# Local attention: score products on the 64 rows of one head, in pairs

## The diff under test

The scores of an even and an odd group (the same tile, the same pairs of heads) are issued together, at every second u. Within the two groups the products alternate between rows 0 to 63 with the first group's bank and rows 64 to 127 with the second group's bank. Keys are kept once, copied without the multiplication; the input `upper` isn't loaded.

```diff
-        KT2 = [carve(qk_cols, 4 * NT * P, [P, 4, NT * P]), carve(o_cols, NT * INNER, [P, 4, NT * P])]
+        KT2 = carve(qk_cols, 4 * NT * P, [P, 4, NT * P])
...
-                        if u + LAG2 < len(LOCAL):
-                            t, g = LOCAL[u + LAG2]
+                        if u % 2 == 0 and u + LAG2 < len(LOCAL):
+                            n2 = u + LAG2
+                            t, g = LOCAL[n2]
                             if g == 0:
                                 pe.wait_ge(qkT_ready, due(qkT_ready, it, l * 2 * NT + 2 * t + 1))
-                            b = take(("s2", l, u + LAG2), (e2_ready, l * len(LOCAL) + u + LAG2))
-                            par, heads, tiles = local_groups(t)[g]
+                            heads, tiles = local_groups(t)[g][1:]
                             w = P * len(tiles)
                             for i, h in enumerate(heads):
-                                last = mm(b[:, i * w:(i + 1) * w], QT2[:, h // 2, t * P:(t + 1) * P],
-                                          KT2[par][:, h // 2, tiles[0] * P:tiles[0] * P + w], start=True, stop=True)
-                            last.then_inc(full_of(("s2", l, u + LAG2)), 1)
+                                for par in range(2):
+                                    key = ("s2", l, n2 + par)
+                                    b = take(key, (e2_ready, l * len(LOCAL) + n2 + par)) if i == 0 else bank_of(key)
+                                    rows = slice(HD2 * par, HD2 * par + HD2)
+                                    last = mm(b[:, i * w:(i + 1) * w], QT2[rows, h // 2, t * P:(t + 1) * P],
+                                              KT2[rows, h // 2, tiles[0] * P:tiles[0] * P + w], start=True, stop=True)
+                                    if i == len(heads) - 1:
+                                        last.then_inc(full_of(key), 1)
...
-                        for par in range(2):
-                            last = f(KT2[par][:, :, t * P:(t + 1) * P], b[:, :].rearrange("p (h t) -> p h t", h=4), ACT.Copy, scale=W["upper"][:, par:par + 1])
-                        last.then_inc(qkT_ready, 1)
+                        copy(KT2[:, :, t * P:(t + 1) * P], b[:, :].rearrange("p (h t) -> p h t", h=4)).then_inc(qkT_ready, 1)
```

More of the change, by code:

```diff
@@ L117, in bass_cross_local_conv_mix_kernel @@
         weight("head_rows", [P, HK], a["head_rows"])
-        weight("upper", [P, 2], a["upper"])
         rot = weight("rot", [P, 2, 4, HD2], a["rot"])
```

## The computation

```python
# B, N, DIM = 32, 256, 256; DEPTH = 2, HEADS = 8, DIM_HEAD = 64, WINDOW = 128
q, k, v = jnp.split(shift_token(x) @ wqkv, 3, axis=-1)      # INNER = 512 each, then to heads
q, k = rotary_xpos(l2norm(q) * qs, l2norm(k) * ksc)
# local_attention: each window of 128 queries sees its own window of keys and the one before
sim = jnp.einsum('bhwid,bhwjd->bhwij', bq, bk)
sim = jnp.where(mask, -jnp.finfo(sim.dtype).max, sim)
attn = jax.nn.softmax(sim, axis=-1)
out = jnp.einsum('bhwij,bhwjd->bhwid', attn, bv)
```

## Where the time went without the edit

| | us | share of the span |
|---|---|---|
| median of 3 runs | 7104.59 | |
| profiled execution's own time | 7110.73 | |
| its span | 7108.9 | |
| PE busy | 6362.3 | 89% |
| DVE busy | 4155.8 | 58% |
| ACT busy | 3235.8 | 46% |
| POOL (GpSimd) busy | 2252.5 | 32% |

### Profiler output for the unedited kernel

How to read it: one execution, slowest core, us unless ns; L and a number is a source line. 1 busy time by engine, 2 the same in 40 slices (tenths; PEclk the granted TensorE clock), 3 DMA queues, 4 the chain that set the end, 5 groups by cost and what they waited for, 6 DMA issues and landing times.

```text
span 7108.9 us, 120267 instructions
## 1 busy us (share of the span) xinstructions
PE 6362.3 (89%) x38430; PEld 4932.2 (69%) x38430; DVE 4155.8 (58%) x11007; ACT 3235.8 (46%) x8480; POOL 2252.5 (32%) x2723
## 2 busy tenths in 40 slices
PE   6699898998989899898998989899898998989899
PEld 3477676776867677676776767677676776767677
DVE  4465566556565565566556565555566556555555
ACT  1244445344453544445354453544445354444544
POOL 0124243143422324243142423324243142423324
PEclk7799999999999999999999999999999999999999
DMA  3001010010100101010010200101010010200101
GB/s 112 7 7 44 7 33 25 7 50 1 48 10 19 38 7 44 7 36 22 7 50 1 49 8 22 35 7 44 7 38 19 7 50 1 50 7 23 34 7 46
DMA packets 313140, 184.46 MB, mean 26 GB/s; under 512 B 15252, under 2 KB 310164, under 8 KB 312468
## 3 DMA queue, kind: packets, MB, share of 16 engines
q1 hardware_dynamic: 312468, 176.08, 9.6%
HBM read 165.52 MB, written 10.52 MB: 25 GB/s over the span
## 4 chain that ended last, share of the span: by engine, by line
PE 45%; issue 35%; DVE 11%; POOL 6%; ACT 3%; POOLq 0%; DVEq 0%; ACTq 0%; SPq 0%; DMA 0%
PE bank L740 12%; PE bank L470 5%; PE bank L481 4%; PE bank L705 4%; POOL e_cols L1541 2%; PE bank L751 2%; PE bank L673 2%; PE bank L769 2%; DVE h_cols L1303 2%; PE bank L645 2%; PE bank L592 2%; PE bank L624 2%; DVE ss L1290 1%; DVE o_cols L1312 1%; PE bank L744 1%
## 5 line engine op out<-in xcount | busy, mean ns | idle before, releaser
L740 PEld LDWEIGHTS bank<-qk_cols,o_cols 128*128 128x128 f32 x8192 | 955.5, 191 | 163.8 <-issue 162.1
L740 PE MATMUL bank<-qk_cols,o_cols 128*128 128x129 f32 x8192 | 1041.7, 280 | 6.6 <-DVE mx L1452 6.5
L854 ACT ACTIVATE e_cols<-e_cols,mx 128x256 f32<-128x256 f32 (+1 forms) x2048 | 860.4, 478 | 241.0 <-DVE mx L1217 227.8
L1576 POOL TENSOR_TENSOR o_cols<-h_cols 128x256 f32<-128x256 f32 x1024 | 622.9, 630 | 734.5 <-DVE h_cols L1403 638.0
L1532 POOL TENSOR_TENSOR rstd<-rstd,half 128x2 f32<-128x2 f32 x160 | 112.2, 701 | 2314.0 <-DVE rstd L1169 2314.0
L1556 POOL TENSOR_TENSOR h_cols<-h_cols,rotl 128x256 f32<-128x256 f32 x512 | 545.8, 1086 | 800.5 <-DVE h_cols L1303 800.5
L1442 DVE TENSOR_TENSOR e_cols<-bank,third 128x512 f32<-128x512 f32 x512 | 353.9, 691 | 627.2 <-ACT third L965 625.8
L470 PE MATMUL bank<-w_qkv,F 128*128 128x512 f32 x1536 | 685.4, 596 | 37.3 <-DVE h_cols L1303 26.3
L862 ACT COPY e_cols<-bank 128x512 f32<-128x512 f32 (+1 forms) x1024 | 593.7, 580 | 133.4 <-PE bank L631 106.9
L481 PE MATMUL bank<-F,w_w 128*128 128x256 f32 x2816 | 621.0, 379 | 23.3 <-DVE F L1202 23.3
L481 PEld LDWEIGHTS bank<-F,w_w 128*128 128x128 f32 x2816 | 527.1, 189 | 102.6 <-ACT F L845 30.0
(11 more groups left out here) (235 smaller groups left out, 12026.9 us busy)
## 6 DMA issues: line engine op xcount, KB each, us to landing
qk_cols<-tap_rows SPq DMA_DIRECT2D x512, 260.0 KB, 3.4
xin<-in_x SPq DMA_DIRECT2D x17, 512.0 KB, 3.5
out<-y SPq DMA_DIRECT2D x16, 512.0 KB
w_qkv<-in_L_ffn_wqkv SPq DMA_DIRECT2D x2, 1536.0 KB, 9.9
w_w<-in_w1p SPq DMA_DIRECT2D x2, 1408.0 KB, 13.7
ctxT<-in_ctxT SPq DMA_DIRECT2D x16, 154.0 KB, 3.4
tap_rows<-F SPq DMA_DIRECT2D x4, 514.0 KB, 8.4
w_w<-in_w2p SPq DMA_DIRECT2D x2, 768.0 KB, 11.7
```

Source lines behind the costliest of these rows:

```text
L740: last = mm(b[:, lo:lo + P + 1], S4[:, (u + 1) % DR, n, jt, :], band[:, (u + 1) % BR, n, jt:jt + P + 1][:, ::-1], start=j == 0 and jt == 0 ...
L854: last = f(e, e, ACT.Exp, bias=mx[:, u % ER, g:g + 1], scale=sign)
L1576: g.tensor_tensor(S4[:, u % DR, n], after, middle, op)
```

## Expected

The prediction took TensorE to bound the body of the local stage. Its terms, 100 + 7 + 10 - 25 - 10 = 82 us saved, gave 7022 us, 8 times in 10 between 6975 and 7080 us.

## Measured

New time over old: 1.0207, so slower.

The kernel after takes 7252.34 us (median of four runs, 7237.4 to 7266.65) against 7104.43 us for the kernel before: 1.0207 times its time, 95% interval 1.0186 to 1.0228. It is 148 us slower.

The account below looks back on a forecast made before the run.

Parts of the forecast that it names:

- The score products overlap: In local stages, 64-row products of an odd-tile pair overlap, saving 0.78 us a pair, four pairs a stage: 100 us.
- a floor in the load of the stationary operand: For even tiles, this load limits the saving to at most 0.22 us a pair; 7 us counted in all.
- The first odd-tile pair of a stage is mostly lost, 25 us: At each local stage's start PE waits for DVE and ACT anyway, so this pair's 25 us are mostly lost.
- Pairing costs 10 us: In local stages, scores of two groups arrive together and leave a shorter lead for softmax: some 10 us more.
- One key copy less gives 10 us: At each local stage's start, ACT dropping a 0.69 us copy per tile saves about 0.3 us: 10 us.
- The other side that it named: 64-row products don't overlap and two groups delay the transposes, 0.5 us a stage: 7120 us; chance of slower 0.05.

## Afterwards

### Why the prediction was wrong

The prediction was 7022 us, 82 us faster; the kernel came out 148 us slower. A stage below is the local attention of one layer in one step, 32 in all. Its scores come in twelve groups, 0 to 11, of which the change issues two together as a pair.

Step by step:

- **The score products overlap: right, and undersized.** The prediction took four 256-column products of a pair at 1.06 us instead of 1.84, from 32-row products in the second round, and that was measured. For the 128-column products of an even tile it saw a floor in the load of the stationary operand and counted 0.11 us a pair; measured was 1.16 us for the pair instead of 1.90, so 0.74. Against a kernel with the same paired order over 128 rows and two key copies, the stages of the changed kernel are 4.64 us shorter at full clock, 148 us in all, where 107 us had been summed for the products and 10 for the copy.
- **The first odd-tile pair of a stage is mostly lost, 25 us: not seen.** In the same comparison the stretch from the start of the stage to the transposes of group 2 is 2.66 us shorter at full clock. It holds one even and two odd pairs, which save 2.30 us.
- **Pairing costs 10 us: this step failed.** The prediction had thought of a shorter lead for softmax, not of the banks and of the order of DVE's program. With pairs over full rows the kernel took 7251.23 us at nearly the clock of before (0.944), 149 us more. TensorE's idle time is 2.63 us a stage more. At the start of a stage, the scores that used to fill the wait for the exponentials are issued ahead of it (0.83 us more idle time). In mid-stage, groups 6 and 7 need the banks of groups 4 and 5 together (1.46 us, where the kernel before has none). DVE frees these late: ahead of them in its program stands the division of the outputs of tile 0, which waits 3.32 us for products with the values. In the kernel before it waits there as long (3.50 us), but hardly anything hangs on it, because group 7 is issued one round later and into another bank.
- **The clock wasn't in the sum at all: the largest term.** The prediction took full clock in the body as given. Products on 64 rows, issued one group at a time with no added wait, took 7218.11 us; the same kernel with these products over 128 rows took 7104.99 us, and the only difference is the rows. With 64 rows three stages ran at a granted clock of 0.50 for most of their length, one of them for 46 us in which TensorE was busy without a gap, and there the clock returned only in the 128-row output projection. Over 128 rows it fell too but was always back within a few us.
- **One key copy less gives 10 us: right in the stage, not seen in the total.** With one copy, single groups and 128 rows, a stage is 0.31 us shorter at full clock, 10 us in all. The kernel is at 1.0005 times before, as the lower clock took 19 us more outside the local stages.
- **The other side that it named** (products that don't overlap, transposes delayed, 7120 us) is not what happened.

The main cause is the two together. The mid-stage wait that pairing brings is followed by a fall of the clock to 0.50 in 25 of the 32 stages, and with score products on 64 rows it stays there for up to 20.5 us in which TensorE is busy all the time. With pairs over 128 rows it was back within a few us. In the 32 local stages the lower clock takes 198 us more than before; at full clock they would be 37 us shorter (148 us won, mostly by the overlap, and 111 us lost, mostly in waits). The rest of the span is 17 us shorter.

Without its partner each of the two still had a price of its own: pairs over full rows took 7251.23 us, with little lost to the clock in the stages but without the overlap, and single groups on 64 rows took 7218.11 us. In the changed kernel itself, the second fall was prevented in two ways. With DVE dividing the outputs of tile 0 one softmax later, so that the bank of group 4 comes free sooner, it took 7072.66 us, 0.9961 times the kernel before (0.9947 to 0.9974). With filler products of 128 rows put between the two waits it took 7151.24 us, 101 us less though it does more. In both the part behind the wait ran at full clock in every stage.

The Trainium skill, in "TensorE: Matmul & The Clock Gate" (What's actually happening), says that the gate follows how busy the engine has been recently, idle for the 1.2 GHz level and busy for 2.4 GHz. The fall after idle time agrees with the traces; that busy time in the records brings the clock back does not: 10.00 us busy of 10.00 at 0.50, several times in a row. Here the measurement decides.

The Trainium skill says in "TensorEngine Tiling (Array Packing)" (Key Properties) that a change of tiling mode drains TensorE. The traces fit this without showing the drain itself: a round (scores of one group, transposes, products with the values) took 2.49 us at full clock with its scores on 64 rows between 128-row work, and 2.20 us when they used 128 rows. Pairs halve the number of such changes.

Left open: why the clock stays low in some stages of 64-row products (with single groups three of 32 lasted 64 us, eight about 45.4 us, the others 41.2 to 41.5) and returns in others with the same order of work; and why the lower clock took 46 us less outside the local stages in that kernel than in its control over 128 rows. The wait at the start of the stage was not removed in any run, and neither was the signal moved that frees a score bank only with DVE's maximum, 0.7 us after the bank was last read.

### What to carry to other kernels

When products are issued earlier or together, follow the ring of banks to the instruction that frees each one, and read that engine's program order ahead of it: an engine with time to spare can stand at another wait, and a wait that was harmless before can become the one that counts. Take the clock as a term of the sum wherever PE has short waits, and the more so where the work behind them uses part of the rows. In this kernel full-width work next to a wait paid though its result was thrown away (101 us). Moving one DVE step turned this change from 148 us slower to 29 us faster than the kernel before on the same chip.

### What the runs showed of the hardware that was not expected

- Sixteen records of 64 rows and 128 columns, alternating between two halves and two banks, took 1.16 us; eight records of 128 rows and 128 columns took 0.95 us. So what holds eight records of 65 columns at 0.84 us is no floor for these, which come to 0.58 us for eight.
- TensorE was busy for 100% of 46 us at a granted clock of 0.50, with 64-row score products, 128-row transposes and 65-column products; it was 0.95 on average in the 6.4 us from 859.00 on, when products of 128 rows and 256 columns had been running since 855.56.
- A round of TensorE's work (scores of one group, transposes, products with the values) costs 0.29 us more when its score products use 64 rows and stand alone (2.49 against 2.20 us).
